# Gated graph network on one core: another order of the entry work, with part of it on other engines

**Profiler page.** The page is one execution under the profiler, slowest core; times in us unless marked ns, Lnnn a source line. Parts: engine busy times, 40 slices in busy tenths (PEclk is TensorE's granted clock), DMA queues, the critical chain, the costliest instruction groups (busy, mean ns, idle before and its releaser), DMA issues.

```text
span 390.7 us, 6458 instructions
## 1 busy us (share of the span) xinstructions
PE 362.5 (93%) x2116; PEld 184.8 (47%) x2116; DVE 313.1 (80%) x615; ACT 279.5 (72%) x416; POOL 311.2 (80%) x280
## 2 busy tenths in 40 slices
PE   7578899999999999999999999999999999999931
PEld 6234344555555554555555555555555555555410
DVE  3998888787868898989879897797866768677884
ACT  3355687787878787778788778787787777777630
POOL 2346989999989999889898898898786886867640
PEclk9798999999999999999999999999999999999995
DMA  8593494527552548393752966446281519465452
GB/s 237 124 167 90 79 118 87 108 54 162 82 118 47 106 101 144 55 158 65 143 97 56 142 101 118 45 77 112 51 139 30 100 37 129 86 109 81 75 88 54
DMA packets 176353, 38.80 MB, mean 99 GB/s; under 512 B 159041, under 2 KB 176193, under 8 KB 176321
## 3 DMA queue, kind: packets, MB, share of 16 engines
q1 hardware_dynamic: 175600, 37.67, 54.7%
q10 hardware_dynamic: 720, 0.72, 0.7%
HBM read 13.21 MB, written 4.19 MB: 45 GB/s over the span
## 4 chain that ended last, share of the span: by engine, by line
PE 75%; DVE 8%; SPq 4%; DMA 4%; issue 3%; POOL 2%; ACT 1%; POOLq 0%; DVEq 0%
PE ps_r L319 8%; PE ps_r L317 8%; PE ps_r L318 8%; PE ps_z L317 7%; PE ps_z L319 7%; PE ps_z L318 7%; PE ps_agg L311 4%; PE ps_agg L312 4%; PE ps_hn L317 4%; PE ps_hn L319 4%; PE ps_hn L318 4%; PE ps_in L319 4%; PE ps_in L318 4%; PE ps_in L317 4%; DMA x_in<-in_x 2%
## 5 line engine op out<-in xcount | busy, mean ns | idle before, releaser
L734 POOL TENSOR_TENSOR hT<-n,d 128x512 f32<-128x512 f32 x79 | 100.6, 1274 | 38.1 <-DVE d L553 38.1
L728 POOL TENSOR_TENSOR d<-hT,n 128x512 f32<-128x512 f32 x79 | 102.6, 1298 | 2.6 <-ACT n L420 2.6
L420 ACT ACTIVATE n<-t,bih,unscale 128x512 f32<-128x512 f32 x79 | 64.2, 813 | 37.7 <-DVE t L547 37.6
L533 DVE TENSOR_TENSOR agg_hl<-ps_agg,agg_hl 128x512 f16<-128x512 f32 x80 | 54.8, 685 | 42.0 <-ACT agg_hl L403 41.6
L741 POOL TENSOR_TENSOR hT_hl<-hT,hT_hl 128x512 f16<-128x512 f32 x64 | 74.2, 1159 | 5.7 <-ACT hT_hl L439 5.0
L413 ACT ACTIVATE ps_z<-ps_z,bsum,unscale 128x512 f32<-128x512 f32 x80 | 60.1, 751 | 7.3 <-PE ps_z L319 6.7
L403 ACT CAST agg_hl<-ps_agg 128x512 f16<-128x512 f32 x80 | 46.8, 585 | 25.6 <-PE ps_agg L312 25.3
L407 ACT ACTIVATE r<-ps_r,bsum,unscale 128x512 f32<-128x512 f32 x79 | 61.5, 779 | 4.6
L541 DVE SCALAR_TENSOR_TENSOR t<-ps_hn,bhn,r 128x512 f32<-128x512 f32 x79 | 59.0, 747 | 7.1 <-ACT r L407 5.0
L547 DVE TENSOR_TENSOR t<-ps_in,t 128x512 f32<-128x512 f32 x79 | 54.7, 692 | 8.2
L553 DVE TENSOR_TENSOR d<-ps_z,d 128x512 f32<-128x512 f32 x79 | 53.8, 681 | 1.1 <-POOL d L728 1.0
(11 more groups left out here) (101 smaller groups left out, 693.3 us busy)
## 6 DMA issues: line engine op xcount, KB each, us to landing
x_in<-in_x SPq DMA_DIRECT2D x16, 256.0 KB, 3.6
adj_in<-in_adj SPq DMA_DIRECT2D x16, 256.0 KB, 4.8
x_block<-in_x SPq DMA_DIRECT2D x60, 64.0 KB, 2.4
out<-x_block SPq DMA_DIRECT2D x60, 64.0 KB, 2.0
nat<-hT_hl SPq DMA_TRANSPOSE x64, 3.3
wt<-in_weight_t ACTq DMA_DIRECT2D x1, 320.0 KB, 4.5
hT_hl<-nat SPq DMA_TRANSPOSE x16, 3.2
out<-x_in SPq DMA_DIRECT2D x2, 128.0 KB, 2.0
```

The costliest lines, as they stand in the source:

```text
L420: nc.scalar.activation(n_sb[k % 2][:, :], t_sb[k % 2][:, :], ACT.Tanh, bias=bih[:, 2:3], scale=unscale[:, 0:1]).then_inc(n_ready, 1)
L728: nc.gpsimd.tensor_tensor(d_sb[k % 2][:, :], hT[g][:, :], n_sb[k % 2][:, :], ALU.subtract).then_inc(diff_ready, 1)
L734: nc.gpsimd.tensor_tensor(hT[g][:, :], n_sb[k % 2][:, :], d_sb[k % 2][:, :], ALU.add).then_inc(h_ready, 1)
```

**Old kernel.**

| what | value |
| --- | --- |
| time, median of 3 runs | 393.13 us (391.79 to 394.67) |
| profiled execution, its own time | 392.76 us |
| its span | 390.7 us |
| PE busy | 362.5 us (93%) |
| POOL busy | 311.2 us (80%) |
| DVE busy | 313.1 us (80%) |
| ACT busy | 279.5 us (72%) |
| chain that ended last | PE 75%, DVE 8%, SPq 4%, DMA 4%, issue 3%, POOL 2% |

**Reference program.**

```python
h = jnp.maximum(_layernorm(x, axis=-1), 0.0)
A = (adj != 0).astype(x.dtype)
for l in range(5):
    m = jnp.einsum('bnd,de->bne', h, weight[l])
    agg = jnp.einsum('bij,bid->bjd', A, m)
    gi, gh = agg @ w_ih.T + b_ih, h @ w_hh.T + b_hh
    i_r, i_z, i_n = jnp.split(gi, 3, axis=-1)
    h_r, h_z, h_n = jnp.split(gh, 3, axis=-1)
    r, z = jax.nn.sigmoid(i_r + h_r), jax.nn.sigmoid(i_z + h_z)
    n = jnp.tanh(i_n + r * h_n)
    h = (1.0 - z) * n + z * h
out = x + h * mask[..., None]
```

**Change tried.** The order of the first loads changes, and w_hh is loaded by SP instead of ACT's queue. Groups 1 to 3 are normalised on ACT as x times rstd plus a shift, which POOL makes from mean and rstd. The edges of groups 0, 2, 3 and 4 are made on POOL by `(adj == 0) == 0`. All five V products are made ahead of the loop; those of layers 1 to 4 are copied unscaled to v_raw by ACT and scaled and split in later steps. Statistics have 8 buffers instead of 3, and those of groups 3 and 4 stand ahead of the loop. The mask for the last group alone is loaded, and the four loads of block masks are spread out. Removed and added waits on semaphores follow from this and are shown where they touch the order.

```diff
-        ADJ_RING, NAT0_RING, NAT_RING, STAT_RING, Z_RING = 6, 3, 4, 3, 3
+        POOL_EDGES, ACT_NORMS = (0, 2, 3, 4), (1, 2, 3)
+        ADJ_RING, NAT0_RING, NAT_RING, STAT_RING, Z_RING = 6, 3, 4, 8, 3
...
+        stat_step = [-1, -1, -1, -1, -1, 1] + [stat_of[g] for g in range(FIRST_GROUPS, G)]
+        norm_step = [-1, -1, -1, 0, 0, 2] + [norm_of[g] for g in range(FIRST_GROUPS, G)]
+        nat_hi_step = [-1, -1, -1, 0, 1, 3] + [norm_of[g] + 1 for g in range(FIRST_GROUPS, G)]
+        nat_lo_step = [-1, -1, -1, 0, 1, 3] + [norm_of[g] + 1 for g in range(FIRST_GROUPS, G)]
+        edge_step = [-1, -1, -1, -1, -1, 3] + [norm_of[g] + 1 for g in range(FIRST_GROUPS, G)]
+        LATE_V = {1: 2, 2: 7, 3: 12, 4: 17}
+        V_BANKS = [ps_in, ps_z[1], ps_z[2], ps_r, ps_z[0]]
...
-            for g in range(4):
-                load(g)
-            plan += [(nat_lo_step[g] + (1.7 if g >= EARLY else g * 0.1), 0, turn_h0, g) for g in range(G)]
-            plan += [(max(-0.9, FIRST_AT[g] - 14) + g * 0.01, 2, load, g) for g in range(4, G)]
+            plan += [(max(nat_lo_step[g], -0.5) + (0.7 if g < FIRST_GROUPS else 1.7), 0, turn_h0, g) for g in range(2, G)]
+            plan += [(max(FIRST_AT[g] - 14, 2.0 if g < 7 else 2.6), 2, load, g) for g in range(FIRST_GROUPS, G)]
+            load_x(0)
+            sp.dma_start(whh[:, :], w_hh_t).then_inc(whh_loaded, DMA)
+            load_x(1)
+            load_adj(0)
+            load_adj(1)
+            load_x(2)
+            turn_h0(0)
+            load_x(3)
+            load_adj(2)
+            load_x(4)
+            load_adj(3)
+            turn_h0(1)
+            load_adj(4)
+            load(5)
...
                     if k == 0:
                         pe.wait_ge(whh_lo_ready, 1)
-                        pe.wait_ge(v_lo_ready, 1)
+                        pe.wait_ge(v_raw_ready, L - 1)
...
-                elif k >= 1:
-                    pe.wait_ge(v_lo_ready, k + 1)
...
-            for layer in range(3):
-                v_product(layer)
+            v_product(0)
+            v_product(1)
             pe.wait_ge(squares_ready, 3)
             pe.wait_ge(ones_ready, 1)
             nc.tensor.matmul(ps_hn[:, 0:GATES], ones[:, :], squares[:, :], start=True, stop=True).then_inc(squares_done, 1)
+            for layer in range(2, L):
+                v_product(layer)
             aggregate(0)
...
-                for layer, at in LATE_V.items():
-                    if at == step:
-                        v_product(layer)
...
+            def act_normalise(g):
+                i = ACT_NORMS.index(g)
+                act.wait_ge(shift_ready, i + 1)
+                take_x_bank(act, "norm", g)
+                for b in range(GRAPHS):
+                    last = nc.scalar.activation(graph(ps_x, b), x_in[g][:, b, :], ACT.Identity, bias=shift[i][:, b:b + 1],
+                                                scale=rstd[g % STAT_RING][:, b:b + 1])
+                last.then_inc(act_normed, 1)
+            def v_copy(layer):
+                act.wait_ge(v_done, layer + 1)
+                nc.scalar.copy(v_raw[layer][:, :], V_BANKS[layer][:, 0:W3]).then_inc(v_raw_ready, 1)
...
             square(2, whh[:, :], W3, W3)
+            v_copy(1)
             nat_high(0)
+            v_copy(2)
+            v_copy(3)
+            v_copy(4)
...
             v_high(0)
+            act_normalise(1)
             nat_high(1)
             agg_high(0)
-            v_high(1)
-            v_high(2)
+            act_normalise(2)
             nat_high(2)
...
+                for g in ACT_NORMS:
+                    if norm_step[g] == step:
+                        act_normalise(g)
+                        nat_high(g)
...
             statistics(0)
+            normalise(0)
             statistics(1)
-            normalise(0)
             weight_bound()
-            edge_matrix(0)
             nat_low(0)
             weight_scale()
-            normalise(1)
+            edge_matrix(1)
...
             v_low(0)
-            edge_matrix(1)
+            weight_unscale()
+            statistics(2)
             nat_low(1)
             agg_low(0)
-            statistics(2)
-            v_low(1)
-            v_low(2)
-            normalise(2)
-            edge_matrix(2)
+            statistics(3)
+            statistics(4)
             nat_low(2)
...
+                if g in ACT_NORMS:
+                    j = ACT_NORMS.index(g)
+                    nc.gpsimd.tensor_scalar(minus_mean[j][:, :], moment[i][:, :, 0], -1.0, 0.0, ALU.mult,
+                                            ALU.add).then_inc(minus_mean_ready, 1)
+                    pool.wait_ge(minus_mean_ready, j + 1)
+                    pool.wait_ge(rstd_ready, g + 1)
+                    nc.gpsimd.tensor_tensor(shift[j][:, :], minus_mean[j][:, :], rstd[i][:, :],
+                                            ALU.mult).then_inc(shift_ready, 1)
+            def edges_early(g):
+                pool.wait_ge(adj_loaded[g % ADJ_RING], DMA)
+                nc.gpsimd.tensor_scalar(edges[g][:, :], adj_in[g % ADJ_RING][:, :], 0.0, 0.0, ALU.is_equal,
+                                        ALU.is_equal).then_inc(pool_edges_ready, 1)
...
             root_of_variance(0)
-            root_of_variance(1)
+            edges_early(0)
             pool.wait_ge(bound_ready, 3)
             nc.gpsimd.tensor_tensor(root[:, :], bound[:, :], minus_half[:, 0:1], ALU.pow).then_inc(root_ready, 1)
+            root_of_variance(1)
             root_of_variance(2)
+            edges_early(2)
+            root_of_variance(3)
+            root_of_variance(4)
             h0(0)
-            for g in range(EARLY, G):
-                if stat_step[g] < 0:
-                    root_of_variance(g)
+            edges_early(3)
...
+                if step == 1:
+                    root_of_variance(5)
...
                     if FIRST_AT[g] == step + 1:
                         h0(g)
+                        if g == 1:
+                            edges_early(4)
```

More of the change, by code:

```diff
@@ L113, in gnn_kernel @@
         scale, unscale = sb("scale", [P, 1]), sb("unscale", [P, 1])
-        masks = sb("masks", [P, G, GRAPHS])
+        masks = sb("masks", [P, GRAPHS])
         block_masks = sb("block_masks", [P, G, P // BLOCK, GRAPHS])
         x_block = ring("x_block", X_RING, [P, GRAPHS, P // BLOCK, BLOCK])
-        ADJ_RING, NAT0_RING, NAT_RING, STAT_RING, Z_RING = 6, 3, 4, 3, 3
+        POOL_EDGES, ACT_NORMS = (0, 2, 3, 4), (1, 2, 3)
+        DVE_EDGES = [g for g in range(G) if g not in POOL_EDGES]
+        DVE_NORMS = [g for g in range(G) if g not in ACT_NORMS]
+        ADJ_RING, NAT0_RING, NAT_RING, STAT_RING, Z_RING = 6, 3, 4, 8, 3
         x_in = ring("x_in", G, [P, GRAPHS, P])
@@ L131, in gnn_kernel @@
         rstd = ring("rstd", STAT_RING, [P, GRAPHS])
+        minus_mean, shift = (ring(name, len(ACT_NORMS), [P, GRAPHS]) for name in ("minus_mean", "shift"))
+        v_raw = ring("v_raw", L, [P, W3])
         ps_r, ps_hn, ps_in, ps_agg, ps_x = bank("ps_r"), bank("ps_hn"), bank("ps_in"), bank("ps_agg"), bank("ps_x")
@@ L153, in gnn_kernel @@
         var_ready, rstd_ready, normed_ready = sem("var_ready"), sem("rstd_ready"), sem("normed_ready")
+        pool_edges_ready, act_normed = sem("pool_edges_ready"), sem("act_normed")
+        minus_mean_ready, shift_ready = sem("minus_mean_ready"), sem("shift_ready")
+        v_raw_ready = sem("v_raw_ready")
         edges_ready, nat0_hi_ready, nat0_lo_ready = sem("edges_ready"), sem("nat0_hi_ready"), sem("nat0_lo_ready")
@@ L185, in part, with wait_edges, wait_normed @@
             return t[:, i * GRAPHS:(i + 1) * GRAPHS, :].rearrange("p g c -> p (g c)")
-        EARLY, FIRST_GROUPS = 3, 6
+        FIRST_GROUPS = 6
         stat_of, norm_of = entry_steps(FIRST_AT, [k + 2 for k in LEAVING], FIRST_GROUPS)
[L190 to L198, removed]
+        stat_step = [-1, -1, -1, -1, -1, 1] + [stat_of[g] for g in range(FIRST_GROUPS, G)]
[5 more added lines that the diff above has]
+        V_BANKS = [ps_in, ps_z[1], ps_z[2], ps_r, ps_z[0]]
+        def wait_edges(eng, g):
+            if g in POOL_EDGES:
+                eng.wait_ge(pool_edges_ready, POOL_EDGES.index(g) + 1)
+            else:
+                eng.wait_ge(edges_ready, DVE_EDGES.index(g) + 1)
+        def wait_normed(eng, g):
+            if g in ACT_NORMS:
+                eng.wait_ge(act_normed, ACT_NORMS.index(g) + 1)
+            else:
+                eng.wait_ge(normed_ready, DVE_NORMS.index(g) + 1)
         holders = [("norm", g) for g in range(G) if norm_step[g] < 0]
         for step in range(ITEMS + 3):
-            holders += [("v", v) for v, at in LATE_V.items() if at == step]
             holders += [("out", k) for k in LEAVING if k + 2 == step and k != LAST]
@@ L214, in take_x_bank @@
                 eng.wait_ge(nat0_lo_ready, which + 1)
-            elif kind == "v":
-                eng.wait_ge(v_lo_ready, which + 1)
             else:
@@ L232, in load_adj @@
```

(64 more changed lines are left out.)

8 lines of the change are left out of this document (2 added, 6 removed).

**Predicted.** TensorE was taken to bound the kernel from 60 us on, so only the entry could gain: 5, 1 and 1.5 us less 1.5 us, 6 us in all, giving 387.1 us, 8 times in 10 between 383.0 and 391.0.

**Effect.** New time over old: 0.9845, so faster.

The kernel takes 387.11 us (386.68 to 387.65, 4 runs) against 393.25 us before, measured beside it (391.79 to 394.67, 4 runs). The ratio is 0.9845, with a 95% interval of 0.9806 to 0.9883: faster by 6.1 us in the medians. The profiled executions differ by less: 387.21 against 392.76 us, spans of 385.4 and 390.7 us, 5.3 us apart.

A forecast was written before the change was run, and what follows sets the result against it.

The forecast's parts named there:

- What bounds: From 60 us on TensorE is busy for all 20 us of a stretch at full clock; only the entry can shorten the end.
- Group 2's transpose and the clock: Entry: transpose some 5 us earlier; the 2.63 us TensorE wait, second clock drop and part of DVE's delays go, 5 us gained.
- The normalisations taken off DVE: Entry: moved off DVE with edges and two V splits, helping bring group 2's transpose earlier; counted within the 5 us.
- The first item: Entry: item 0 starts about 1 us earlier, since group 0 is normalised before group 1's statistics.
- V out of the loop: Loop: V products of layers 3 and 4 leave it, gaining about 1.5 us.
- What POOL takes back: Entry: four POOL comparisons of 1.2 us each and ACT's group 3 normalisation ahead of the first tanh cost 1.5 us.
- The sum: Whole kernel: gains of 5, about 1 and about 1.5 us, less 1.5 us taken back, make 6 us.

**Why the time was as predicted, and which steps were not.**

The time, 387.1 us, was met; of the steps that led there the main one failed as a cause, and the terms for the first item, for V and for what POOL costs were off or could not be measured.

**What bounds.** That TensorE bounds the kernel after the entry, so that only the entry can change the end, held: the lead over the kernel before (how much earlier an item's first matmul starts) is 5.30 us at item 18 and 5.30 us at item 79.

**The main cause.** The kernel is faster because the waits that left POOL idle in the entry are gone together, so that POOL's own work is what bounds it there now. From its first to its eighth difference (the pass that POOL makes once per item) it was idle for 5.4 us before and is for 0.3 us after; with a start 0.6 us earlier and 0.4 us more work that is 5.3 us, the lead that lasts and the difference of the two spans. The chain of releases agrees. In the changed kernel it is on POOL from 17.4 us to beyond 60. In the kernel before it ran through SP's queue twice: ahead of group 2's transpose, up to 30.2 us, and through four block mask loads that held the queue for 5.4 us from 50.2 us on, with a transpose behind them that landed at 59.6 us.

Several limits of nearly the same height stood there, and no single part tried in the old kernel lowered the time by more than 0.4 us: group 2's transpose ahead of the mask and of group 6's loads gave 392.2 us against 392.6; the normalisations on ACT 395.0 against 393.0; the same behind earlier statistics 392.9, V early 395.3, and V early with those normalisations 394.8, each against 392.7 us. Taken out of the changed kernel, the move of the normalisations was worth 2.9 us (390.0 against 387.1 us: POOL was just as full, but its first difference came at 28.1 instead of 25.5 us) and the place of group 2's transpose 1.3 us (388.4 us, with intervals that touch). These two do not add up to the 6 us, and what the rest of the change gives is not shown part by part.

**Group 2's transpose and the clock, 5 us of gain.** Here the step failed. The prediction took TensorE's wait of 2.63 us for the transpose of item 2's group, and the clock of 0.66 behind it, as the main part of the loss. The wait and the drop did go, the transpose was issued 4.3 us earlier, and item 2 started 5.35 us earlier. But with that transpose alone put first in the old kernel, item 2 started 2.73 us earlier, the drop went too, and the time was the same (ratio 0.9987, 0.9971 to 1.0002). DVE, busy for 4.97 of the 5 us up to 30 us, reached its pass for the next item at 29.44 us (29.38 before), and POOL's second difference began at 33.46 us (33.39 before). Of the lead 0.8 us was left from item 4 to item 7, and it went where TensorE waited 1.1 us for a transpose behind the four block mask loads. With the transpose put behind the loads again in the changed kernel, the wait (2.91 us) and a low clock (0.74 from 30 to 35 us) came back, and it cost 1.3 us. So the wait that ended last at item 2 was not what held the items behind it. The normalisations taken off DVE, which the prediction named in half a sentence, were worth more (2.9 us), and only together with the rest.

**The first item, 1 us.** It started 0.5 us earlier, at 14.76 us. Two variants of the changed kernel with the same work up to there started it at 14.26 and 14.27 us, so this start varies by as much as was gained. The time from its start to item 1's fell from 7.02 to 5.84 us. The low clock ended earlier (0.73 instead of 0.50 from 15 to 20 us, with TensorE busy for 5.00 instead of 4.74 us of these 5), and 5 us at 0.23 more are 1.15 of the 1.18 us; that was not predicted. With the normalisations put back on DVE the clock was 0.50 there again, and the time 7.01 us.

**V out of the loop, 1.5 us.** Not a term that can be added. V (the product of weight and w_ih for a layer) made early and nothing else made the old kernel 2.6 us slower (395.3 us): with item 5 started 2.7 us earlier, an aggregation waited 2.53 us at 60.5 us for a transpose that stood behind four block mask loads, 5.35 us of SP's queue. That trace, of an execution of 393.5 us, shows only a part of the 2.6 us. V put back into the changed kernel cost 6.2 us (393.3 us), of which a wait of 5.5 us for the bank ps_x belongs to the place where it was put back, so V's own price is not measured.

**What POOL takes back, 1.5 us.** Mis-sized: 2.65 us of a lead of 7.95 were lost again between item 5 and item 18, while POOL was nearly full (34.38 of 34.71 us up to its eighth difference). One comparison of the adjacency with zero takes 1.93 us, not 1.2: the estimate came from a pass with two inputs and no constant operands, and a pass with one input took 1.6 times as long. On DVE the comparison took 0.42 us at its fastest, and 1.12 us in the median of the sixteen in the kernel before. The Trainium skill, "GPSIMD Engine Reference", section "Engine selection", says that GpSimd is about half as fast as VectorE for passes with two inputs and about at line rate for one input; the trace does not agree for this pass of one input with two chained comparisons, with 1.93 against 0.42 us, and it agrees for two inputs, with 1.27 against 0.68 us for a difference. Still, two of the four comparisons back on DVE changed the time by too little to be told (386.3 us, ratio 0.9844 against 0.9845): POOL then waited 3.3 us for DVE and ACT. So the 2.65 us are what POOL's full stretch took back, not the price of the comparisons alone.

**The sum.** Gains of 7.5 us less 1.5 us were predicted; 7.95 less 2.65 us were found in the traces, and 6.1 us in the medians. That the result fits to a tenth is luck: the gain was put down mainly to one place in the queue, and what POOL costs was taken as 1.5 us where 2.65 us were found.

**What stays open.** The edges of groups 0 and 2 on POOL were not tried on DVE. The four block mask loads, on the chain of the kernel before, were not spread out in the old kernel nor put in a row in the changed one: this is the nearest rival for a part of the gain, and it is untested. Neither was the early V tried with the new order of the queue, nor the new order of the first loads by itself. That queue and engines together make the gain is read from the traces of the kernel with V early and the ACT normalisations, where TensorE waits 3.8 us at 29.6 us and 2.5 us at 60.5 us for transposes behind slow loads; it was not run with the queue mended.

**What to carry to other kernels.**

When several queues are nearly full in the same stretch, the wait that ends last at one instruction is not its price: follow the engine that is full behind it (here DVE, then POOL) to the item at which two traces run parallel again, and take the gain there. A pass that is moved to another engine may cost time unless what feeds it comes earlier too (here 2 us lost with the old order of the statistics, nothing gained with the new one), and relieved engines may gain nothing while slow loads still stand ahead of transposes in an in-order DMA queue. Look for such loads along the whole entry: the four that stood on the chain here were issued 20 us behind the wait that drew the eye. Leave-one-out runs of a joint change and one-at-a-time runs from the old kernel measure different things; both were needed here.

**What the runs showed of the hardware.**

- Loads in runs of 16 bytes kept the queue for long for their size. The full mask (32 KB, four floats in a run) was followed by an x load that took 3.92 us to issue, where the one ahead of it took 0.51; that the mask is the reason is inferred, and the x load behind it took 1.49 us where a transpose stood ahead of the mask. Four block masks of 32 KB each, in a row, held the queue for 5.4 us, and a median of 4.2 us passed from issue to landing, where 256 KB of x took 3.6 us over the whole run and 5.1 us in the first 75 us. The Trainium skill, "DMA: Bandwidth & Descriptors", section "Specifications", puts the least transfer for line rate at 512 bytes; the trace agrees in kind, with an eighth of the bytes taking about as long.
- The same comparison on DVE took from 0.41 to 1.39 us. One of 1.30 us began at 26.36 us and ended at 27.66, while POOL ran a difference from 26.12 to 27.39 us. The Trainium skill, "SBUF — State Buffer", section "Who interferes with whom", says that a pass of VectorE in a two-port mode, which such a pass can enter, and a pass of GpSimd exclude each other, and the one that comes second waits for the whole of the first; the trace agrees with these times, though it does not show the mode.
- One pass of four normalisations took 1.61 us on ACT and 1.35 us on DVE, so the move made the work dearer. It paid in the changed kernel (2.9 us), where DVE was wanted for other passes, and not by itself in the old one.
